# Weights of the second block copied on chip by VectorE and ScalarE, and rows gathered four tiles ahead, in a routed expert layer

### What does this kernel compute?

```python
x = x + xattn(layernorm(x), ctx, ctx)             # 2048 rows of 256
n = layernorm(x)
logits = n @ gate                                 # 8 experts
w, idx = top_k(logits, 2); w = softmax(w)
h = silu(n @ w0[e]) * (n @ w1[e])                 # for the two experts of a row; 256 -> 512
x = x + sum_e w[e] * (h @ wo[e])                  # 512 -> 256
```

### What does the change do?

Three things change.

1. The DMA that fills the second block's weights goes. In its place VectorE copies w0 (two copies of 128x512) in the first slot of a group of four (tiles 0, 4, 8, 12) and ScalarE copies w1 (two copies); in the slot after, each copies one half of wo (one copy of 128x512). The copies read the weights on chip by a register's address, for which each engine first loads the expert's number. SyncE's program loses its loop and TensorE waits for the engines' counts (`w0_copied`, `w1_copied`, `wo_copied`) in place of `staged`.
2. Rows are gathered four tiles ahead: `GX = 4`, four lists `gidx`, four buffers `gx` (two more, in the tile `normed`) and four semaphores. The first four gathers stand ahead of the loop, and slot t issues the gather of tile t+4.
3. The loops are cut in another way. Before: tiles 0 to 3, then three rounds of four, 16 and 17, eight rounds of two, and the last two. After: tiles 0 to 3, two rounds of four (4 to 11), 12 to 17 written out, three rounds of four (18 to 29), and 30 to 35 written out.

```diff
-        gx = [pt[:, 7, i] for i in range(2)]
+        gx = [pt[:, 7, i] for i in range(2)] + [normed[:, i] for i in range(2)]
...
-            with engine.Fori(0, NMIX - 1) as i:
+            with engine.Fori(0, NMIX - 2) as i:
...
-            for j in range(NMIX):
-                if j > 0:
-
-                    sp.wait_ge(y_full, EVERY * j)
-                for c in range(1, PER):
-                    e = sp.value_load(expert_of[0:1, PER * j + c:PER * j + c + 1])
-                    for to, weights, n in ((w0_st, w0_view, KC), (w1_st, w1_view, KC), (wo_st, wo_view, FC)):
-                        sp.dma_start(to[c - 1], weights[:, bass.ds(e * n, n), :]).then_inc(staged, 16)
...
-                if sl.has(-2):
-
-                    g.wait_ge(x_turned, sl.t - 1)
+                if sl.has(-GX):
+
+                    g.wait_ge(x_turned, sl.t - GX + 1)
...
-                if sl.has(2):
-                    gather(sl.at(2))
+                if sl.has(GX):
+                    gather(sl.at(GX))
...
+            def stage(sl):
+
+                n = sl.c % EVERY
+                if n < PER - 1:
+                    e = a.value_load(expert_of[0:1, bass.ds(PER * sl.j + n + 1, 1)])
+                    for k in range(KC):
+                        a.activation(w1_st[n][:, k, :], w1_sb[:, bass.ds(e * KC + k, 1), :].rearrange("p o f -> p (o f)"),
+                                     ACT.Copy).then_inc(w1_copied, 1)
+                if 0 <= n - 1 < PER - 1:
+                    e = a.value_load(expert_of[0:1, bass.ds(PER * sl.j + n, 1)])
+                    a.activation(wo_st[n - 1][:, FC // 2:, :], wo_sb[:, bass.ds(e * FC + FC // 2, FC // 2), :],
+                                 ACT.Copy).then_inc(wo_copied[1], 1)
...
                 if sl.has(-1):
                     evac_inter(sl.at(-1))
+                if not sl.plain and sl.c < AFTER:
+                    stage(sl)
...
+                if n < PER - 1:
+                    e = expert_block(sl, n + 1)
+                    for k in range(KC):
+                        v.tensor_copy(w0_st[n][:, k, :], w0_sb[:, bass.ds(e * KC + k, 1), :].rearrange("p o f -> p (o f)")
+                                      ).then_inc(w0_copied, 1)
+                if 0 <= n - 1 < PER - 1:
+                    e = expert_block(sl, n)
+                    v.tensor_copy(wo_st[n - 1][:, 0:FC // 2, :], wo_sb[:, bass.ds(e * FC, FC // 2), :]).then_inc(wo_copied[0], 1)
...
                 if sl.mixed:
-                    pe.wait_ge(staged, (sl.j + 1) * STAGED * 16)
+                    pe.wait_ge(w0_copied, (sl.j + 1) * KC * (PER - 1))
+                    pe.wait_ge(w1_copied, (sl.j + 1) * KC * (PER - 1))
```

More of the change, by code:

```diff
@@ L341, in xattn_ffn_kernel @@
         gidx_done = sem("gidx_done")
-        gx_in = [sem(f"gx_in{i}") for i in range(2)]
+        gx_in = [sem(f"gx_in{i}") for i in range(GX)]
         x_turned = sem("x_turned")
@@ L354, in xattn_ffn_kernel @@
         late_done = sem("late_done")
-        staged = sem("staged")
+        w0_copied = sem("w0_copied")
+        w1_copied = sem("w1_copied")
+        wo_copied = [sem(f"wo_copied{i}") for i in range(2)]
         late_out = sem("late_out")
@@ L380, in xattn_ffn_kernel, with __init__ @@
         class Slots:
[L382 to L385, removed]
+            def __init__(self, i, c, plain=False):
+                self.i, self.c, self.plain = i, c, plain or c >= AFTER + EVERY - 1
+                self.t, self.par, self.buf = EVERY * i + c, c % 2, c % GX
+                self.turn = i + c // GX + 1
                 self.peeled = isinstance(i, int)
-                if step == EVERY and c < AFTER + EVERY - 1:
-                    self.mixed = c % EVERY == EVERY - 1
-                    self.j = i + c // EVERY
+                self.j = i + c // EVERY
+                self.mixed = not self.plain and c % EVERY == EVERY - 1
+                if self.plain:
+                    self.col = self.t
+                else:
                     self.col = self.j if self.mixed else NMIX + (EVERY - 1) * self.j + c % EVERY
-                else:
-                    self.mixed = False
-                    self.col = self.t
             def at(self, d):
-                return Slots(self.i, self.c + d, self.step)
+                return Slots(self.i, self.c + d, self.plain)
             def has(self, d):
@@ L408, in run_slots @@
                 step(Slots(0, c))
-            with engine.Fori(0, NMIX - 1) as i:
+            with engine.Fori(0, NMIX - 2) as i:
                 for c in range(EVERY, 2 * EVERY):
                     step(Slots(i, c))
-            for c in range(AFTER, AFTER + 2):
+            for c in range(AFTER - EVERY, AFTER + 2):
                 step(Slots(0, c))
[L414 to L417, removed]
+            rounds = (NT - GX - AFTER - 2) // EVERY
+            if rounds > 1:
+                with engine.Fori(0, rounds) as i:
+                    for c in range(AFTER + 2, AFTER + 2 + EVERY):
+                        step(Slots(i, c, True))
+            else:
+                rounds = 0
+            for c in range(AFTER + 2 + EVERY * rounds, NT + 1):
                 step(Slots(0, c))
@@ L788, in _ @@
             g.wait_ge(zero_out, 16)
-            gather(Slots(0, 0))
-            gather(Slots(0, 1))
+            for c in range(GX):
+                gather(Slots(0, c))
             g.wait_ge(x2_out, (ST - 2) * 16)
@@ L1197, in _ @@
             v.wait_ge(told_full, 1)
-            for i in range(2):
-                v.tensor_copy(gidx[i][:, :], pv_ps[:, 0, NMIX + i:NMIX + i + 1]).then_inc(gidx_done, 1)
+            for c in range(GX):
+                sl = Slots(0, c)
+                if not sl.mixed:
+                    v.tensor_copy(gidx[c][:, :], pv_ps[:, 0, sl.col:sl.col + 1]).then_inc(gidx_done, 1)
             then(v.tensor_copy(tok[:, :], pv_ps[:, 0, 0:NTL]))
@@ L1259, in experts @@
             def experts(sl):
-                if sl.has(2):
-                    next_gather(sl.at(2))
+                if sl.has(GX):
+                    next_gather(sl.at(GX))
                 if sl.has(0):
@@ L1590, in output @@
                 if sl.mixed:
+                    for half in wo_copied:
+                        pe.wait_ge(half, (sl.j + 1) * (PER - 1))
                     for k in range(FC):
```

36 lines of the change are left out of this document (20 added, 16 removed).

### Where does the old version spend its time?

The page is one execution under the profiler, slowest core; times in us unless marked ns, Lnnn a source line. Parts: engine busy times, 40 slices in busy tenths (PEclk is TensorE's granted clock), DMA queues, the critical chain, the costliest instruction groups (busy, mean ns, idle before and its releaser), DMA issues. The chain is left out here.

```text
span 514.5 us, 10232 instructions
## 1 busy us (share of the span) xinstructions
PE 444.7 (86%) x3288; PEld 226.1 (44%) x3289; DVE 282.1 (55%) x597; ACT 235.0 (46%) x463; POOL 212.3 (41%) x237
## 2 busy tenths in 40 slices
PE   4948998889889999886688997997989899999991
PEld 4312343334333443333334553554546466656650
DVE  7798989886989899747694221221212122222220
ACT  2654987876887889844003222221212222222220
POOL 8565040536262522594111443444353644444422
PEclk9765999997999999968669999899989999999997
DMA  8766579688677824189913243443532322222321
GB/s 246 218 178 180 145 201 224 203 236 226 190 208 213 248 81 156 48 308 400 373 42 126 42 136 58 94 104 57 153 58 36 52 41 51 41 41 42 51 29 20
DMA packets 46622, 71.49 MB, mean 139 GB/s; under 512 B 6521, under 2 KB 34490, under 8 KB 46586
## 3 DMA queue, kind: packets, MB, share of 16 engines
q1 hardware_dynamic: 32858, 44.78, 30.2%
q0 software_dynamic: 11424, 24.12, 19.3%
q10 hardware_dynamic: 2304, 2.10, 1.3%
HBM read 46.08 MB, written 24.58 MB: 137 GB/s over the span
## 5 line engine op out<-in xcount | busy, mean ns | idle before, releaser
L990 DVE TENSOR_REDUCE mx<-max_ps 128x4 f32<-128x1024 f32 x128 | 149.9, 1215 | 19.3 <-PE max_ps L1312 19.3
L847 ACT ACTIVATE pt<-ring_ps 128x512 f32<-128x512 f32 x256 | 139.1, 598 | 31.5 <-PE ring_ps L1436 27.8
L1579 PE MATMUL max_ps<-w_sb,pt 128*128 x256 | 116.3, 597 | 0.9 <-ACT pt L911 0.9
L774 POOL DMA_INDIRECT out<-rb,sidx x36 | 56.8, 1578 | 112.8 <-DVE gidx L1237 46.8
L1268 DVE TENSOR_TENSOR pt<-pt,max_ps 128x512 f32<-128x512 f32 x36 | 24.7, 687 | 115.0 <-issue 69.7
L1453 PE MATMUL pv_ps<-pt,w_sb 128*27 128x256 f32 (+2 forms) x1024 | 80.6, 399 | 1.0 <-ACT pt L847 0.5
L1579 PEld LDWEIGHTS max_ps<-w_sb,pt 128*128 128x128 f32 x256 | 46.5, 192 | 48.1 <-issue 47.9
L1312 PE MATMUL max_ps<-K,Q 48*128 48x256 bf16 x512 | 53.4, 289 | 11.2 <-DVE mx L990 11.2
L1436 PE MATMUL ring_ps<-Q,K 50*128 50x256 f16 x512 | 52.6, 285 | 12.0 <-ACT pt L847 8.5
L918 ACT ACTIVATE pt<-ring_ps 128x512 f32<-128x512 f32 x36 | 21.5, 597 | 75.5 <-PE ring_ps L1539 75.5
L761 POOL DMA_INDIRECT pt<-xrow,gidx x36 | 36.1, 1004 | 37.1 <-DVE gidx L1199 18.7
(11 more groups left out here) (206 smaller groups left out, 512.0 us busy)
## 6 DMA issues: line engine op xcount, KB each, us to landing
w_sb<-in_L_ffn_w_kernel POOLq DMA_DIRECT2D x16, 512.0 KB, 10.7
K<-k_img SPq DMA_DIRECT2D x14, 448.0 KB, 6.2
Q<-q_img SPq DMA_DIRECT2D x14, 448.0 KB, 7.6
k_img<-kpart SPq DMA_DIRECT2D x28, 192.0 KB, 3.7
q_img<-qpart SPq DMA_DIRECT2D x28, 192.0 KB, 3.5
wo_sb<-in_L_ffn_wo_kernel POOLq DMA_DIRECT2D x8, 512.0 KB, 12.9
Q<-in_L_ffn_w_kernel SPq DMA_DIRECT2D x8, 512.0 KB, 4.3
acc<-pvs SPq DMA_DIRECT2D x6, 512.0 KB, 3.1
```

The lines of the kernel that those rows point to most:

```text
L774: g.indirect_dma_start(xacc, bass.IndirectOffsetOnAxis(ap=sidx[sl.par][:, 0:1], axis=0), y_sb[sl.par], None, compute_op=ALU.add).then_inc( ...
L847: a.activation(pt[:, (2 * i + h) % PTN, :, :], bank(key)[:, :, :], ACT.Exp, scale=SCALE).then_inc(ring_read, 1)
L990: v.tensor_reduce(mx[:, t % 2, :, :, p].rearrange("q mt h -> q h mt"), max_ps[n % 2][:, :, :, :], axis=AX.X, op=ALU.max).then_inc(max_read, 1)
L1579: last = nc.tensor.matmul(flat(max_ps[sl.par][:, bank_of]), lhsT=xT[sl.par][:, k * P:(k + 1) * P], rhs=weight(w, e, KC, k), start=(k == 0) ...
```

### How long did it take before?

| | |
|---|---|
| median of 3 runs | 518.39 us (512.19 to 519.58) |
| profiled execution, own time | 516.27 us |
| its span, first to last instruction | 514.5 us |
| TensorE busy | 444.7 us (86%) |
| VectorE busy | 282.1 us (55%) |
| ScalarE busy | 235.0 us (46%) |
| GpSimd busy | 212.3 us (41%) |
| mean granted TensorE clock | 0.925 of full speed |

### Did it help?

Run time went down by 3.2%.

The changed kernel takes 500.49 us (median of 4 runs, 499.44 to 502.43), the kernel before 518.19 us on the same chip. The ratio is 0.968 with an interval of 0.960 to 0.977. The forecast was 501.8 us in a range of 496.0 to 508.5. The profiled execution of the changed kernel took 499.44 us.

A forecast was written before the change was run, and what follows sets the result against it. TensorE was taken to bound the expert stage, losing time only where it waits. 516.27 less 15.5 for the gather, nothing for copies, DMA and loops, gives 500.8 us profiled; with 502.9 from the median, the middle is 501.8, range 496.0 to 508.5.

The forecast's parts named there:

- The wait is the gather's place in GpSimd's queue: TensorE's four waits, 8.0 us, come from gathers queued behind the late scatter; gathering four tiles ahead removes them all.
- The size of the saving: Expert stage, products of tile 3 to 20: 117.56 us falls to 101.76 to 103.32, saving 14.2 to 15.8, taken as 15.5.
- the lower bound of a group, 23.79: TensorE's time for a group of four tiles without waits, if its 6.60 us step falls to the plain 5.82.
- the 6.60 step: TensorE's last step before the next mixed tile (308.32 to 314.92), 0.78 above a plain step; kept in the first group.
- Where the rest of a wait goes: TensorE's extra time beyond the 2.53 us wait was laid to that stretch's lower granted clock and to restarting.
- The scatter chain keeps up, just: GpSimd's five scatters per group, 4.6 us each, need 23.0 us against TensorE's 23.8 to 24.6, so they delay nothing.
- The spare of 3 us: Some 3 us between the tightest scatter's landing (33.3) and VectorE's need of it (about 36), counted from the mixed tile's product.
- VectorE waiting for a scatter's landing: A sign that would show the prediction wrong: VectorE held until one of GpSimd's scatters has landed; no size given.
- The copies: First slot of a group: VectorE 2.1 us (3.6 dear), ScalarE 1.8 (3.0 dear), hidden in idle time, costing nothing.
- The DMA that goes: Twelve staging loads leave SyncE's queue, where nothing but the end's waits stands behind them; put at nothing.
- Copies and indirect DMAs hold each other up: Rival, chance 0.09: VectorE's copies and GpSimd's scatter at 304.34 delay each other, about 2 to 4 us, giving 504 us.
- Sum: 516.27 less 15.5 gives 500.8 us for the profiled execution; 502.9 from the median, and the middle, 501.8, was forecast.

The follow-up runs named there:

- the loops alone: The changed kernel with rows gathered two tiles ahead and weights staged by DMA, as before, so only the new loop cut remains; 515.99 us, ratio 1.005 to the kernel before.
- the run with staged weights: The changed kernel with the second block's weights still staged by DMA in place of copies, rows gathered four tiles ahead; 500.18 us, ratio 0.974 to the kernel before.

### Why was the prediction right, step by step?

*The wait is the gather's place in GpSimd's queue.* Shown: four tiles ahead, with nothing else changed against the loops alone, removes every wait and reaches the changed kernel's stage, and moving the one gather removes its one wait. What the prediction did not see is that the gather behind the late scatter was only the first of several that the chain of scatters holds up.

*The size of the saving.* Taken were 15.5 us within 14.2 to 15.8; the stage lost 117.56 - 101.24 = 16.3. The term was under-sized because the lower bound of a group, 23.79, assumed that the 6.60 step falls to 5.82 in the three later groups and keeps the first at 24.57. It fell to 5.91 in the first as well (307.84 to 313.75), so all four groups are about 23.8 to 23.9. With staged weights and the gather four ahead it does so too, so the excess of that step went with the gather's distance. The prediction kept the first group because "nothing in it was late", and that reading was wrong. In the kernel before, tile 7's gather, issued at 306.24 beside the staged loads, took 5.1 us to land in place of 2.8. No matmul stood idle for it, but TensorE's queue did: the rows of its weight loads (PEld) and of the experts' numbers are

```profile
311.35 0.14 PEld L1529 LDWEIGHTS ring_ps<-ident,pt 128*128 128x128 f32 x1 [0.27 <-DMA pt<-xrow,gidx]
```

```profile
L1556 PEldq TENSOR_LOAD <-expert_of x2: 298/300/302, 313.3 to 313.7; - x2
```

The queue's lead was gone, the loads ended at 313.99, just ahead of the turning at 314.16, and the step took 6.60 us. In the changed kernel they start 2.7 us before the turning that they stand ahead of (310.54 and 313.22).

*Where the rest of a wait goes.* The prediction laid what a wait costs beyond itself to the lower clock and to restarting. Restarting is right, and the clock has little part in it: in the kernel before the stretch of 342 to 370 us has the granted clock 1.00 and its group is 28.11 us, that of 314 to 342 us has 0.94 and 28.24. The wait of 1.35 us in the kernel with copies and the gather two ahead cost 3.17 at full clock, and there the queue's work behind the wait fills most of the rest. Four kernels have four such waits each, of 0.21 to 2.71 us; the step from one hidden product to the next is longer than in the changed kernel by the wait and another 1.0 to 1.9 us, with no regard to the length of the wait. What makes it 1.0 or 1.9 is not settled.

*The scatter chain keeps up, just.* The issues were forecast at 14.0, 19.5, 24.1, 28.7 and 33.3 us from the product of the mixed tile; counted from 289.87 they came at 14.0, 19.5, 24.2, 28.8 and 33.5 (303.86, 309.36, 314.09, 318.70, 323.32). The spare of 3 us was wrong, since the tightest is another one: the mixed tile's own scatter, issued at 303.86, is what VectorE is last to get before it weighs tile 5 at 307.83. TensorE's output for it ends at 307.56 (305.67 and 1.89), and 0.27 us from there is about what VectorE takes when it waits for TensorE alone (0.24 at 313.62); so nothing is spare and next to nothing is lost. "VectorE waiting for a scatter's landing" was one of the prediction's signs of being wrong, and the list of waits of the changed kernel does have it:

```profile
DVE sidx L1318 <- DMA out<-rb,sidx: 6.9, 5, 1.4
```

These times count from VectorE's instruction before, not from TensorE's output. The sign was badly chosen: the waits of up to 4.1 us in the run with staged weights do no harm either.

*The copies.* VectorE's were taken at 0.77 us each, with 1.52 as the dear end, and are 0.43 (0.86 for two); ScalarE's at 0.60 with 1.18, and two take 1.15 us. The register work was put at 0.6 us on each; 0.24 and 0.18 us of idle time stand ahead of the copies, so part of it ran while the engine still worked. Hidden, as forecast: without them nothing changes, and with six nothing changes either. *The DMA that goes* was put at nothing, and that is what it is once the gather is four ahead.

*Copies and indirect DMAs hold each other up.* The rule that the Trainium skill's page "SBUF — State Buffer", section "SBUF: two separate sides", states came with a time of 504 us. That time did not come, but the hold-up is real. In the changed kernel two scatters of the stage meet copies, and only the end of them: the one at 303.86 begins when all but 0.17 us of the copying is done, and takes 1.64 us against 1.59 alone. With 0.77 us a copy, as forecast, it would have met the whole of the second one. That the rival did not show is owed to copies half as long as forecast, which is luck so far as the argument goes. Where more copies were made to meet a scatter, it was held up in all six cases. In four of them it takes 1.74 to 1.91 us, and one copy 0.54 to 0.62 in place of 0.42, so that each engine seems to have waited for the other. In two it takes 2.17 and 5.95 us and ends about its usual length after the last copy. That agrees with the Trainium skill's page: the scatter was kept out while the copies lasted. In those two VectorE has no idle time ahead of its copies, in the other four 0.23 to 0.60 us; whether that decides it is not shown. No case costs TensorE anything that its steps show.

*Sum.* The profiled execution was 16.8 us below that of before, 16.3 of it in the stage; the forecast of the profiled time, 500.8, lies 1.4 above 499.44.

### What carries over to other kernels?

When a DMA that an engine waits for stands in an in-order queue behind another that waits for a landing, look first at how far ahead it can be issued: two more buffers gave 14.4 us of the stage here (115.65 to 101.24), a better order alone 5.8 (115.65 to 109.88). Two edits that shorten the same wait do not add, so each must be run alone before the gain is shared out between them. A wait on the bounding engine cost more than its length in this kernel (16.3 us of stage for 8.0 of waits, 10.5 for 4.9, 8.6 for 3.0): each wait cost itself and 1.0 to 1.9 us in which the queue, its lead gone, did its register work in the open. So many short waits can cost more than one long one of the same sum, and a wait that stops the queue alone, with the matmuls still busy, can cost too (the 6.60 us step). Price a wait by the spacing of the engine's work with and without it, and not by the idle time alone. And look at every group before calling a hold-up small: two groups with six copies showed 0.2 us, the third 0.6, and one with sixteen 4.4.

### What did the runs show of the hardware?

- A 128x512 float32 copy on chip takes VectorE 0.42 to 0.43 us, and in a row without idle time one begins every 0.34 us (sixteen in 5.45 us); ScalarE's two take 1.15 us.
- An indirect scatter that GpSimd issues beside six or sixteen such copies takes 1.74 to 1.91 us in four cases and 2.17 and 5.95 us in two, against 1.58 alone (median); in the two it ends 1.5 us after the last copy.
- 1.5 MB of loads beside a scatter hold up the next one that depends on it to 7.0 to 7.8 us (gather four ahead, weights by DMA), where it is 4.5 to 4.7 between dependent scatters in the changed kernel.
- A wait of TensorE's queue costs more than itself: 16 waits of 0.21 to 2.71 us, in four kernels, each made the step longer by the wait and 1.0 to 1.9 us; at full granted clock the loads of registers behind the wait, 0.30 us each, fill a part of it.
